# Value products of 64-key attention with V stationary in four column tiles, and the result transposed back

### What does this kernel compute?

```python
x = x + tanh(g_xattn) * xattn(layernorm(x), ctx, ctx, mask, Wq, bq, Wk, bk, Wv, bv)
x = x + tanh(g_ffn) * ffn(layernorm(x), w_up, w_down)

def xattn(query, key, value, mask, ...):        # 16 heads of 8, no 1/sqrt(d)
    q, k, v = (y @ W.T + bias, split into heads)
    score = einsum('bhqd,bhkd->bhqk', q, k) + where(mask == 0, -1e10, 0)
    return einsum('bhqk,bhkd->bhqd', softmax(score), v)

def ffn(x, w_up, w_down):                       # ternary weights, rms norm before each
    return ternary_linear(gelu(ternary_linear(x, w_up)), w_down)
```

### What does the change do?

The value product of a head pair is turned round: before, the probabilities (128 keys x 64 queries) were stationary and V moved, with a row of 54 columns (its own 18 and the next 36) so that each head pair's result filled its place. Now V (128 x 18) is stationary in one of four column tiles of 32, and the 64 columns of probabilities move. The result has features on partitions: ScalarE copies a unit's 128 x 512 of it to SBUF, TensorE transposes it in four 128 x 128 blocks to the other bank of `ps_o`, and VectorE normalises once a unit. Rows of `ps_o` that no product writes are zeroed once. The orders of TensorE, VectorE and GpSimd are changed to suit. The names of sizes and semaphores that the diff doesn't show are declared as their neighbours are; after the loop ScalarE does `copy_values` for the last unit, and TensorE waits for the zeroed bank before it.

```diff
@@ -136,12 +136,13 @@
         k32 = sb("k32", [P, UP, HQ, 64])
         qm = [sb(f"qm{i}", [P, UP, HQ, HJ, 64], F32R) for i in range(2)]
         km = [sb(f"km{i}", [P, UB, UP, HQ, 64], F32R) for i in range(2)]
-        v_b = [sb(f"v_b{i}", [P, BG * HP * 2 * VC + VW]) for i in range(2)]
+        v_b = [sb(f"v_b{i}", [P, BG * HP * 2 * VC]) for i in range(2)]
         exp_sb = [sb(f"exp_sb{i}", [P, BG, 2]) for i in range(2)]
         nmax = sb("nmax", [P, 2, UB, HQ])
         nmax_hl = sb("nmax_hl", [P, 2, UB, 2, 16], BF16)
         nmaxT = [sb(f"nmaxT{i}", [P, 2 * P], BF16) for i in range(2)]
         prob = sb("prob", [P, UB, HP, S])
+        oT_sb = sb("oT_sb", [P, TOK])
         rden = [sb(f"rden{i}", [P, UP, HP, 2]) for i in range(2)]
         attn = [sb(f"attn{i}", [P, UP, 2, HP, D]) for i in range(2)]
 
@@ -334,7 +336,7 @@
                 pool.wait_ge(s_mix, g + 1)
 
             def residual(u, buf):
-                pool.wait_ge(s_attn, u * UP + UP)
+                pool.wait_ge(s_attn, u + 1)
                 pool.tensor_tensor(X[:, bass.ds(u * UP, UP), :], X[:, bass.ds(u * UP, UP), :],
                                    attn[buf][:, :, :, :, :].rearrange("p t c n d -> p t (c n d)"), ALU.add).then_inc(s_x1, 1)
 
@@ -384,10 +386,6 @@
                                    f_inv[:, bass.ds(g * GP, GP)].unsqueeze(2).to_broadcast([P, GP, P]), ALU.mult).then_inc(f_xn, 1)
 
             def step(g, parity):
-                if known(g, 1, GROUPS):
-                    residual(g * 2 - 1, 1)
-                if isinstance(g, int) and g == GROUPS - 1:
-                    ffn_norm(1, 1)
                 if known(g, 0, GROUPS - 3):
                     layer_norm(g + 3, 1 - parity)
                     mix_keys(g + 3, 1 - parity)
@@ -395,6 +393,10 @@
                     key_columns(g + 1, 1 - parity)
                 if isinstance(g, int) and g == GROUPS - 2:
                     ffn_norm(0, 0)
+                if isinstance(g, int) and g == GROUPS - 1:
+                    ffn_norm(1, 1)
+                if known(g, 1, GROUPS):
+                    residual(g * 2 - 1, 1)
                 residual(g * 2, 0)
                 if known(g, 1, GROUPS):
                     ffn_scalars(g - 1, 1 - parity)
@@ -460,11 +462,18 @@
                                               ACT.Identity, bias=b_c[:, i, a:a + 1], scale=1.0)
                     last.then_inc(done, 1)
 
+            def copy_values(u):
+                act.wait_ge(s_pv_ps, u * UP + UP)
+                need(act, s_o_ps, u)
+                act.copy(oT_sb[:, :], ps_o[:, 0:TOK]).then_inc(s_oT, 1)
+
             def exponentials(g, parity, unit):
 
                 u = g * 2 + unit
                 act.wait_ge(s_st, u + 1)
                 for b in range(UB):
+                    if b == 2 and not (isinstance(u, int) and u == 0):
+                        copy_values(u - 1)
                     if b % 2 == 0:
                         need(act, s_pv_ps, u * UP - UP + b // 2 + 1)
                     cols = exp_sb[parity][:, unit * UB + b, :]
@@ -532,6 +543,7 @@
         @block.vector
         def _(dve):
 
+            dve.memset(ps_o[:, 0:TOK], 0.0).then_inc(s_ozero, 1)
             dve.memset(qm[0][:, :, :, :, :].bitcast(F32), 0.0).then_inc(s_zero[0], 1)
             dve.memset(km[0][:, :, :, :, :].bitcast(F32), 0.0).then_inc(s_zero[0], 1)
             dve.wait_ge(s_const, CONSTANTS)
@@ -659,15 +671,17 @@
                 need(dve, s_st, u - 1)
                 dve.tensor_copy(nmaxT[buf][:, :], ps_s[:, 512:512 + 2 * P]).then_inc(s_nmaxT, 1)
 
-            def normalise(u, buf, pair):
-
-                dve.wait_ge(s_pv_ps, u * UP + pair + 1)
-                got = ps_o[:, 512 * pair:512 * pair + 512].rearrange("p (n w) -> p n w", n=HP)[:, :, 0:2 * VC].rearrange("p n (c e) -> p n c e", c=2)
-                dve.reciprocal(rden[buf][:, pair, :, :], got[:, :, :, D]).then_inc(s_rden, 1)
-                dve.wait_ge(s_rden, u * UP + pair + 1)
+            def normalise(u, buf):
+
+                dve.wait_ge(s_o_ps, u + 1)
+                got = ps_o[:, TOK:2 * TOK].rearrange("p (t n w) -> p t n w", t=UP, n=HP)[:, :, :, 0:2 * VC].rearrange("p t n (c e) -> p t n c e", c=2)
+                dve.reciprocal(rden[buf][:, :, :, :], got[:, :, :, :, D]).then_inc(s_rden, 1)
+                dve.wait_ge(s_rden, u + 1)
                 need(dve, s_x1, u - 1)
-                dve.tensor_tensor(attn[buf][:, pair].rearrange("p c n d -> p n c d"), got[:, :, :, 0:D],
-                                  rden[buf][:, pair, :, :].unsqueeze(3).to_broadcast([P, HP, 2, D]), ALU.mult).then_inc(s_attn, 1)
+                for t in range(UP):
+                    last = dve.tensor_tensor(attn[buf][:, t].rearrange("p c n d -> p n c d"), got[:, t, :, :, 0:D],
+                                             rden[buf][:, t, :, :].unsqueeze(3).to_broadcast([P, HP, 2, D]), ALU.mult)
+                last.then_inc(s_attn, 1)
 
             def ffn_stats(g):
 
@@ -743,8 +757,6 @@
                     stats(g + 3, 1 - parity)
                     dve.wait_ge(s_bn, g + 4)
                 maxima(u + 1, (0, 1))
-                if after:
-                    normalise(u - 1, 1, 1)
                 maxima(u + 1, (2, 3))
                 split_maxima(u + 1)
                 if ahead:
@@ -755,19 +767,19 @@
                 if isinstance(g, int) and g == GROUPS - 3:
                     ternary_weights()
                 take_maxima(u + 1, 1)
-                normalise(u, 0, 0)
+                if after:
+                    normalise(u - 1, 1)
                 if isinstance(g, int) and g == GROUPS - 1:
                     ffn_lo(0, 0)
 
 
                 if more:
                     spread_v(g + 1, 1 - parity, 0)
+                if more:
+                    maxima(u + 2, (0, 1))
                 if after:
                     ffn_stats(g - 1)
                     dve.wait_ge(f_bn, g)
-                if more:
-                    maxima(u + 2, (0, 1))
-                normalise(u, 0, 1)
                 if more:
                     maxima(u + 2, (2, 3))
                     split_maxima(u + 2)
@@ -775,10 +787,10 @@
                     ffn_variance(g - 1, 1 - parity)
                 if more:
                     take_maxima(u + 2, 0)
-                normalise(u + 1, 1, 0)
+                normalise(u, 0)
 
             groups(dve, step, GROUPS, tail=4)
-            normalise(GROUPS * 2 - 1, 1, 1)
+            normalise(GROUPS * 2 - 1, 1)
 
             def mean_square(g):
 
@@ -895,15 +907,25 @@
 
             def weighted_values(g, parity, unit, pair):
 
-                e = g * 2 * UP + unit * UP + pair
-                pe.wait_ge(s_prob, e * 2 + 2)
-                need(pe, s_attn, e - 1)
-                for n in range(HP):
-                    for b in range(2):
-                        at = (unit * UB + pair * 2 + b) * HP * 2 * VC + n * 2 * VC
-                        last = pe.matmul(ps_o[64 * b:64 * b + 64, 512 * pair + 64 * n:512 * pair + 64 * n + VW],
-                                         prob[:, pair * 2 + b, n, :], v_b[parity][:, at:at + VW], start=True, stop=True)
+                u = g * 2 + unit
+                pe.wait_ge(s_prob, u * UB + pair * 2 + 2)
+                if pair == 0:
+                    need(pe, s_oT, u)
+                for b in (pair * 2, pair * 2 + 1):
+                    for n in range(HP):
+                        at, row, col = ((unit * UB + b) * HP + n) * 2 * VC, VP * (n % 4), TOK // 2 * (b // 2) + P * (n // 4) + S * (b % 2)
+                        last = pe.matmul(ps_o[row:row + 2 * VC, col:col + S], v_b[parity][:, at:at + 2 * VC], prob[:, b, n, :],
+                                         start=True, stop=True)
                 last.then_inc(s_pv_ps, 1)
+
+            def values_back(u):
+                pe.wait_ge(s_oT, u + 1)
+                need(pe, s_attn, u)
+                for t in range(UP):
+                    for half in range(2):
+                        last = pe.transpose(ps_o[:, TOK + 2 * P * t + P * half:TOK + 2 * P * t + P * half + P],
+                                            oT_sb[:, 2 * P * t + P * half:2 * P * t + P * half + P], ident[:, :])
+                last.then_inc(s_o_ps, 1)
 
             def ffn_transpose(g, parity):
                 pe.wait_ge(f_xn, g + 1)
@@ -984,8 +1007,10 @@
                     transpose_weights(1)
                 else:
                     ffn_transpose(0, 0)
+                if known(g, 1, GROUPS):
+                    values_back(g * 2 - 1)
+                weighted_values(g, parity, 0, 0)
                 transpose_maxima(g * 2 + 1)
-                weighted_values(g, parity, 0, 0)
                 if more:
                     project_v(g + 1, 1 - parity, 0)
 
@@ -1011,9 +1036,10 @@
                     project(g + 2, parity)
                 elif not more:
                     ffn_transpose(1, 1)
+                values_back(g * 2)
+                weighted_values(g, parity, 1, 0)
```

(9 more changed lines are left out.)

### What did one profiled run look like?

The page is one execution under the profiler, slowest core; times in us unless marked ns, Lnnn a source line. Parts: engine busy times, 40 slices in busy tenths (PEclk is TensorE's granted clock), DMA queues, the critical chain, the costliest instruction groups (busy, mean ns, idle before and its releaser), DMA issues. The chain is left out here.

```text
span 415.3 us, 16542 instructions
## 1 busy us (share of the span) xinstructions
PE 363.3 (87%) x6488; PEld 315.2 (76%) x6488; DVE 321.3 (77%) x860; ACT 216.3 (52%) x357; POOL 240.3 (58%) x355
## 2 busy tenths in 40 slices
PE   1656699999999999999999999887889999999992
PEld 0634578788778788788788888765679999999992
DVE  7737269889889888888888889765468787887874
ACT  1212536555556656656646656534765756566550
POOL 3345806586586586586586581532687576666442
PEclk9978789999999999999999999987899999999996
DMA  5440233323233233233233211200001101011111
GB/s 137 130 114 2 48 90 97 72 68 99 60 79 88 55 83 89 56 80 91 55 78 94 54 28 30 54 3 2 2 0 28 52 25 51 25 51 35 42 51 52
DMA packets 57381, 24.40 MB, mean 59 GB/s; under 512 B 29632, under 2 KB 55168, under 8 KB 57344
## 3 DMA queue, kind: packets, MB, share of 16 engines
q1 hardware_dynamic: 55200, 23.61, 22.3%
q10 hardware_dynamic: 2144, 0.26, 0.4%
HBM read 11.27 MB, written 4.19 MB: 37 GB/s over the span
## 5 line engine op out<-in xcount | busy, mean ns | idle before, releaser
L471 ACT ACTIVATE prob<-ps_q,exp_sb 128x512 f32<-128x512 f32 x128 | 92.4, 773 | 106.3 <-PE ps_q L892 89.0
L645 DVE TENSOR_REDUCE nmax<-ps_s 128x8 f32<-128x512 f32 x128 | 82.3, 685 | 12.8 <-PE ps_s L866 9.6
L904 PE MATMUL ps_o<-v_b,prob 128*64 128x54 f32 x2048 | 75.5, 229 | 0.1
L904 PEld LDWEIGHTS ps_o<-v_b,prob 128*64 128x64 f32 x2048 | 67.2, 141 | 8.7 <-issue 1.4
L1038 PE MATMUL ps_o<-wdT,h 128*128 128x128 f32 x512 | 61.0, 277 | 0.1
L793 DVE TENSOR_REDUCE sq_sum<-prob 128x512 f32<-128x2048 f32 x16 | 60.2, 3761 | 0.9 <-ACT prob L518 0.9
L866 PE MATMUL ps_s<-km,qm 128*128 128x256 f32 x256 | 52.7, 323 | 7.7 <-issue 3.2
L1038 PEld LDWEIGHTS ps_o<-wdT,h 128*128 128x128 f32 x512 | 58.5, 192 | 0.2
L338 POOL TENSOR_TENSOR X<-X,attn 128x256 f32 (+1 forms) x32 | 23.4, 733 | 60.5 <-DVE attn L669 60.1
L866 PEld LDWEIGHTS ps_s<-km,qm 128*128 128x128 f32 x256 | 36.7, 194 | 22.5 <-issue 8.6
L887 PE MATMUL ps_q<-qm,km 32*64 32x256 f32 x1024 | 44.5, 403 | 2.7 <-DVE w_nthr L699 1.3
(11 more groups left out here) (126 smaller groups left out, 695.7 us busy)
## 6 DMA issues: line engine op xcount, KB each, us to landing
X<-in_x SPq DMA_DIRECT2D x16, 256.0 KB, 3.0
ctx_in<-in_ctx SPq DMA_DIRECT2D x16, 256.0 KB, 3.3
qm<-q SPq DMA_DIRECT2D x64, 64.0 KB, 2.0
km<-k SPq DMA_DIRECT2D x64, 64.0 KB, 2.0
out<-ctx_in SPq DMA_DIRECT2D x16, 256.0 KB, 2.3
mask_rep<-in_mask_BxS_ik SPq DMA_DIRECT2D x32, 64.0 KB, 3.1
wu_in<-in_L_ffn_w_up SPq DMA_DIRECT2D x1, 256.0 KB, 8.7
wd_in<-in_L_ffn_w_down SPq DMA_DIRECT2D x1, 256.0 KB, 10.5
```

The lines of the kernel that those rows point to most:

```text
L471: act.activation(prob[:, b].rearrange("p n s -> p (n s)"), ps_q[:, 512 * b:512 * b + 512], ACT.Exp, scale=cols[:, 0:1], bias=cols[:, 1:2]) ...
L645: dve.tensor_reduce(nmax[:, :, :, a], ps_s[:, 512 * (a % 2):512 * (a % 2) + 512].rearrange("p (h b s) -> p h b s", h=2, b=UB), AX.X, ALU.m ...
L904: last = pe.matmul(ps_o[64 * b:64 * b + 64, 512 * pair + 64 * n:512 * pair + 64 * n + VW], prob[:, pair * 2 + b, n, :], v_b[parity][:, at: ...
```

### How long did it take before?

| | |
|---|---|
| median of 3 runs | 414.87 us (414.21 to 419.21) |
| profiled execution | 417.08 us, its span 415.3 us |
| TensorE matmul busy | 363.3 us (87%), mean granted clock 0.959 |
| VectorE, GpSimd, ScalarE busy | 321.3, 240.3 and 216.3 us |
| value products (ps_o<-v_b,prob) | 2048 instructions, 75.5 us |
| reciprocals (rden<-ps_o, 128x16) | 64, 254 ns each |
| scaling (attn<-ps_o,rden, 128x128), in the stretch 100 to 250 us | 38, 292 ns each |
| exponentials (prob<-ps_q) | 128, 773 ns each |

### What happened to the run time?

Change in run time: +5.8%.

The kernel takes 441.34 us (438.51 to 443.07, 4 runs) against 416.73 us before (414.21 to 419.21, 4 runs): a ratio of 1.058, interval 1.049 to 1.068. It is slower by 24.6 us. The profiled execution took 443.07 us, its span is 441.3 us.

The account below looks back on a forecast made before the run. TensorE's work was taken to set the unit time, with VectorE's slack limiting any gain. 0.64 - 0.50 + 0.35 = 0.49 us a unit, about 15 us over 32 units, less a third: 10 us, so 405 us, range 396 to 415.

Parts of the forecast that it names:

- TensorE's sum: Attention loop, per unit: 0.64 us saved, 0.50 us added, 0.35 us of waiting removed; 0.49 us net, about 15 us over 32 units.
- the third taken off for ScalarE's chain, VectorE's queue and the hand-over: Cut from about 15 to 10 us for longer ScalarE chain, VectorE's nearly full queue, slightly longer hand-over to feed-forward part.
- Price of the value products: TensorE, attention loop: a pair's 32 instructions take 0.65 us instead of 0.97, so a two-pair unit loses 0.64 us.
- The fear that instructions can't be issued fast enough: TensorE's short value-product matmuls: if issue doesn't keep up, a pair stays near 0.90 us instead of the possible 0.45.
- Price of the transposes back: TensorE, attention loop: four added transposes a unit, at most 0.60 us, taken as 0.50 us.
- The filled wait: TensorE's 0.39 us wait for the split maxima, filled by transposes back and value products: 0.35 us less a unit.
- The premise that a unit takes as long as TensorE's work: Attention loop: TensorE almost without a gap, 143.85 of 150 us, so unit time is close to its work.
- ScalarE's extra copy: One more 0.58 us copy a unit, between the exponentials and the bias next query scores wait for; 0.2 us if slower.

### Why was the prediction wrong?

Forecast were 405 us, from a shorter TensorE queue; measured were 441.3 us, against 416.7 us before. The main cause is not in the value products. The change also moved GpSimd's residual of a group's second unit behind the layer norm of a later group, the mixing matrices and the key columns. With that order alone put back, the kernel took 414.4 us and not 441.3; with that order alone put into the kernel before, it took 493.2 us and not 417.1. Lines from the trace of the kernel before (start, length, what ran):

```profile
158.05 0.73 POOL L338 TENSOR_TENSOR X<-X,attn 128x256 f32 x1 [1.93 <-DVE attn L669]
...
160.38 0.20 POOL L298 TENSOR_TENSOR ln_ve<-ln_mv,ln_eps 128x4 f32<-128x4 f32 x1 [1.61 <-DVE ln_mv L571]
...
162.52 0.87 DVE L676 BATCH_NORM_STATS2 f_stat<-X 128x6 f32 x4
...
166.31 0.20 POOL L319 COPY exp_sb<-exp_all 128x16 f32 x1 [0.18 <-POOL mix L332]
```

- **The step that failed: only TensorE's sum was made, and the new order of GpSimd and VectorE was given no price.** Its nearest place in the prediction was the third taken off for ScalarE's chain, VectorE's queue and the hand-over, 5 us in all. None of these was it. The diff showed the move, and the trace of before had its price: the attention of that unit was written at 157.85 and its residual ran at 158.05, ahead of a GpSimd block from 160.38 to 166.51 (layer norm, mixing matrices, key columns); VectorE took the statistics that need the residual at 162.52. Behind the block, the residual could end at 167.3 at the earliest, nearly 5 us after VectorE came to the statistics. In the kernel before with the new order, VectorE waited 4.9 to 5.1 us per group between 100 and 250 us. In the kernel after, the change also took two maxima ahead of the statistics, and 2.5 to 2.9 us were left. A group took 17.9 us instead of 15.6.
- **Why a wait of VectorE costs the whole kernel.** In one queue with the statistics stand the maxima that TensorE needs. In the kernel after, 2.69 us of waiting on VectorE became 1.87 us on TensorE in the same group. With the statistics placed behind the maxima, between the two halves of their split, the kernel took 419.3 us although the residual was still late. Placed further back, where they delay the spreading of V, which TensorE's next key scores (the score product of which VectorE takes the maxima) also need, they cost more than at first: 449.2 us.
- **The clock adds a little to it.** After one gap of TensorE of 1.87 us, its granted clock was 0.53 from 168.2 to 171.5 us, and a query product (half of a unit's) that takes 0.78 us took 1.25 us. But of nine groups with such a wait (1.67 to 2.04 us) the clock fell in four only, and a wait of 1.87 us is among both kinds. Groups without a fall took 17.53 us on average, groups with one 18.19 us, and groups of the kernel before 15.63 us. So most of the loss is waiting, about 1.9 us in each of these groups; by these averages the clock is about 0.3 of 2.2 us a group, an estimate of 3 to 4 us in all. With GpSimd's order put back, the granted clock is 1.00 between 100 and 250 us, against 0.97. The Trainium skill, "TensorE: Matmul & The Clock Gate", Part 1, calls the throttled state the default, which activity releases. The rows agree in part: the clock came back to 1.00 while TensorE was busy without a gap, but the same wait did not always end in a fall.
- **Price of the value products: right, a little too careful.** Forecast were 0.65 us a pair in place of 0.97. With GpSimd's order put back, a pair holds TensorE for 0.58 us (from 151.44 to 152.02). The fear that instructions can't be issued fast enough did not come true: 32 of them in 0.58 us are 18 ns each. By the Trainium skill, "TensorEngine Tiling (Array Packing)", Key Properties, different tiles can load and multiply at the same time; the trace agrees, as 32 instructions whose mean length is 228 ns start within 0.58 us.
- **Price of the transposes back: right.** Forecast were 0.50 us a unit, measured 0.53 and 0.58 us.
- **The filled wait, 0.35 us a unit or 11 us in all: the term of the sum that was mis-sized.** It was read from one wait of 0.39 us; over the 19 units between 100 and 250 us TensorE's waits there were 5.7 us, 0.30 us a unit. With GpSimd's order put back, the wait of the weight loads for the split maxima did vanish, from 10.1 to 0.4 us in 150 us. But their waits for maxima and spread V grew from 7.1 to 21.2 us. With TensorE's old place of that transpose put back as well, the wait for the split maxima rose to 13.7 us, and the kernel took about 3 us more, not 11.
- **The premise that a unit takes as long as TensorE's work also failed.** By the measured prices a unit of two pairs loses 0.78 us of value products and gains 0.53 to 0.58 us of transposes, so that TensorE has 0.20 to 0.25 us less to do, 6 to 8 us in all. Its busy time in 150 us fell from 143.85 to 140.34 us. Yet a group took 15.67 us with GpSimd's order put back, and 15.63 before: the freed time went into waits for VectorE, which for the weight loads are 17.2 us in the kernel before and 21.6 us here (split maxima, maxima and spread V together).
- **What stays open** is which chain sets those 15.67 us. TensorE and VectorE each wait for the other, 21.2 us of idle weight load against 12.3 us on VectorE (6.6 for key scores, 5.7 for transposed maxima) in 150 us. Taking the layer-norm statistics out from ahead of the maxima gave 417.5 us, no gain: the wait for maxima fell from 12.5 to 8.2 us and that ahead of the query scores rose. ScalarE's extra copy was not tested by itself. Against it speaks that ScalarE waited 51.1 us of those 150 for query scores, and that the trace lists no wait of TensorE for ScalarE there.

### What carries over to other kernels?

A change of order is a change of its own, and is priced for each queue that it touches: for every instruction that moves, find who waits for it, when that reader comes to it, and what the block now ahead of it costs. Here that was one subtraction on the old trace, 167.3 less 162.5 us, and it outweighed all the arithmetic on the new matmuls. On an engine whose busy share looks harmless (GpSimd was at 58%) such a wait reaches the others through whatever stands behind its reader, and can be taken out at either end: the producer earlier (414.4 us here), or the reader behind the work that others need (419.3 us). Moved to a place where it delays something else that is needed, the reader cost more than before (449.2 us).

### What was unexpected of the hardware?

A 128x18 stationary with 64 moving f32 columns, in four column tiles, runs at 18 ns an instruction, where the kernel's other column-tiled f32 products run at 28 ns (128 moving columns, four tiles) and 30 ns (54 columns, two tiles, the value products before).

Nearly the same wait of TensorE cost clock in some groups and not in others. Of nine groups of the kernel after, a wait of 1.67 to 2.04 us was followed in four by about 3 us at half the clock (0.53 from 168.2 to 171.5 us in one of them), 0.5 to 1.6 us after the wait had ended; in five the clock stayed at 1.00, and waits of 1.87 us were of both kinds. In the kernel before with GpSimd's new order, where TensorE waited up to 4.9 us, the mean granted clock of the span was 0.898, against 0.96, and a projection took 1.94 us in place of 1.08. So the place of one GpSimd instruction changed TensorE's clock, through the waits that it caused.
